# Which operand stands still: the router's product turned round in a fused attention and expert-mixing kernel

## The chip, the cores and the metric

One core of a Trainium2 chip runs the whole program in one launch. The metric is the device time of the launch in microseconds, as the median of several runs. All data are float32.

## The reference

Tokens come as 32 batches of 128, each with 1024 features. The block adds two gated branches to x:

```
x = x + tanh(g_xattn) * attention(layernorm(x), ctx, ctx)      # 16 heads x 4 superpositions
x = x + tanh(g_ffn)   * experts(layernorm(x))

experts(n):                                   # n: tokens x 1024
    logits = n @ router_weight.T + router_bias            # 64 experts
    scores = softmax(logits)
    w, idx = top_k(scores, 8)
    w_dense = w put back at idx, 0 elsewhere              # tokens x 64
    return n * w.sum() + w_dense @ expert_bias
```

The attention mixes the four superpositions of each head with a small matrix ahead of the scores, takes a softmax over the keys per superposition, and projects with Wo.

## The kernel before

Four stages follow one another. A short one builds constants. Two projection stages make keys and values, and then queries, and write them to DRAM as pairs of high and low parts. `output_weights_stage` turns Wo and the router's weights; the latter become `routerT`, eight chunks of 128 features x 64 experts. The last stage, `attention_output_stage`, takes about the second half of the time and holds the change.

That stage treats the 32 batches in units: sixteen steps a batch, and each step scores one unit of heads (`score`, L825), so that a batch has four quarters of four steps. All other work of a batch is laid out behind its scores at fixed distances, which the table `AT` writes out (L621 to L645). Each engine runs the same list of steps, and in each step does whatever is due; so in one step PE may score for batch b, do the softmax's second pass (`shift`, L849) for an earlier unit, add a part of the output projection of batch b-1 or b-2 (`project`, L897), and do a router step of batch b-3. Every engine's queue is in order.

SyncE issues all transfers. For each quarter it loads queries (L764) and keys (L769) of the next batch once `shift` has used the old ones; the last part to be issued is `k_lo`. Between the loads it places the row maxima (L778), once a batch it loads values (L797) and x (L783) and stores a finished batch (L787). The score at the head of a quarter waits for that quarter's load.

The router's steps of a batch, with their distance in steps from the batch's first score:

- `norm` 47, `turn_n` 48 and 50 (PE turns the normalised tokens, L910), `copy_n` 49 and 51 (ScalarE copies them to `xnT`, eight chunks of 128 features x 128 tokens, L1007).
- `route` 52 (L918): eight products with a chunk of `routerT` standing and a chunk of `xnT` moving. Even chunks go to partitions 0 to 63 of the bank pZ, odd ones to 64 to 127, so the logits stand by expert, in two halves that have still to be added.
- `copy_lt` 53 (ScalarE, L1013) copies them to SBUF, and `turn_l` 54 (PE, L924) turns them, so that they stand by token.
- `logits` 55 (VectorE, L1172 to L1174): adds the bias, adds the two halves, takes the maximum.
- `exp` 56 (ScalarE, L1017); `top` 57 (VectorE, L1180 to L1193): the eight largest, their sum, and the gated weights split in a high and a low part.
- `turn_w` 58 (PE, L928), `scale_n` 58 (VectorE, L1200), `copy_w` 59 (ScalarE, L1023).
- `mix` 60 and 62 (PE, L936): the weights times the experts' biases, half of the features each; `final` 61 and 63 (VectorE, L1207) adds them.

Distances count modulo sixteen within a batch's period: route is at step 4, turn_l at 6, logits at 7, top at 9, turn_w at 10, the two mixes at 12 and 14. PE does within a step: score, `turn_att` (L884), shift, project, weigh (L864), `turn_m` (L837), `turn_out` (L877), and then the router's steps. VectorE does the unit's maximum (L1108) first and the splits of the maxima (L1114) near the end of a step.

Of the kernel before, what the change touches and what calls it, by code (L numbers as in the profile page):

```python
# [17 lines left out]
ACT = mybir.ActivationFunctionType  # L18
AX = mybir.AxisListType

P = 128
# [3 lines left out]
E, TOP = 64, 8  # L25
KC = D // P
# [10 lines left out]
def wait(engine, semaphore, value):  # L37

    if not (isinstance(value, int) and value <= 0):
        engine.wait_ge(semaphore, value)  # L40
# [546 lines left out]
def attention_output_stage(nc, k, q_hi, q_lo, k_hi, k_lo, v, x, out):  # L587
# [28 lines left out]
    STEPS = ROUND * UB  # L616
    FILLS = 4
    Y_PERIOD = UB // halves
    CHAIN = 9

    AT = {"fill_v": tuple(1 + 2 * n for n in range(FILLS))}  # L621
    AT["turn_m"] = tuple(UQ * n + 5 for n in range(NQ))
# [10 lines left out]
    AT["turn_n"] = (AT["norm"] + 1, AT["norm"] + 3)  # L633
    AT["copy_n"] = (AT["norm"] + 2, AT["norm"] + 4)
    AT["route"] = AT["copy_n"][1] + 1
    AT["copy_lt"] = AT["route"] + 1
    AT["turn_l"] = AT["route"] + 2
    AT["logits"] = AT["turn_l"] + 1
    AT["exp"] = AT["logits"] + 1
    AT["top"] = AT["exp"] + 1  # L640
    AT["turn_w"] = AT["top"] + 1
# [8 lines left out]
    with ExitStack() as ctx:  # L650
        def sb(name, shape, dt=F32):
            return ctx.enter_context(nc.sbuf_tensor(f"at_{name}", shape, dt))
# [4 lines left out]
        def sem(name):  # L657
            return nc.alloc_semaphore(f"at_{name}")
# [14 lines left out]
        xnT = sb("xnT", [P, KC, P])  # L673
        stats = sb("stats", [P, halves, 6])
        mean_var = sb("mean_var", [P, 2])
        var_rstd = sb("var_rstd", [P, 2])
        logitT = sb("logitT", [P, P])
        logit = sb("logit", [P, 2, E])
        expo = sb("expo", [P, E])
        score_e = sb("score_e", [P, E])  # L680
        rest = sb("rest", [P, E])
# [28 lines left out]
        x_biased, projected, x1_done = sem("x_biased"), sem("projected"), sem("x1_done")  # L710
        stats_done, aggr_done, var_eps = sem("stats_done"), sem("aggr_done"), sem("var_eps")
        rstd_done, n_done, n_turned, n_copied = sem("rstd_done"), sem("n_done"), sem("n_turned"), sem("n_copied")
        lt_done, lt_copied, l_turned = sem("lt_done"), sem("lt_copied"), sem("l_turned")
        router_step = sem("router_step")
        neg_max, router_exp = sem("neg_max"), sem("router_exp")
        w_ready, w_turned, w_copied, mixed = sem("w_ready"), sem("w_turned"), sem("w_copied"), sem("mixed")
# [3 lines left out]
        def due(i, u, at):  # L720

            if (u - at) % UB:
                return None
            ahead = (u - at) // UB
            b = i * ROUND + ahead
            if isinstance(b, int) and not 0 <= b < B:
                return None
            return b, ahead % 2
# [88 lines left out]
        def _(pe):  # L817
# [95 lines left out]
            def route(b):  # L913

                pe.wait_ge(n_copied, (b + 1) * 2)
                for kc in range(KC):
                    part = kc % 2 * E
                    last = nc.tensor.matmul(pZ[part:part + E, 0:P], k.routerT[:, kc, :], xnT[:, kc, :],  # L918
                                            start=(kc < 2), stop=(kc >= KC - 2))
                last.then_inc(lt_done, 1)  # L920

            def turn_l(b):
                pe.wait_ge(lt_copied, b + 1)
                nc.tensor.transpose(pZ[:, 0:P], logitT[:, :], k.ident[:, :]).then_inc(l_turned, 1)  # L924

            def turn_w(b):
                pe.wait_ge(w_ready, (b + 1) * 3)
# [12 lines left out]
            def step(i, u):  # L940
                if d := unit_due(i, u, 0):
                    score(*d)
                for n in range(NQ):
                    if d := due(i, u, AT["turn_att"][n]):
                        turn_att(d[0], n)
                if d := unit_due(i, u, T_LAG):
                    shift(*d)
                for h in range(halves):
                    for part in range(Y_STEPS):
                        if d := due(i, u, AT["y"] + h * Y_PERIOD + part):  # L950
                            project(*d, h, part)
                for n in range(NQ):
                    if d := due(i, u, AT["weigh"][n]):
                        weigh(*d, n)
                for n in range(NQ):
                    if d := due(i, u, AT["turn_m"][n]):
                        turn_m(d[0], n)
                    if d := due(i, u, AT["turn_out"][n]):
                        turn_out(d[0], n)
                for h in range(halves):  # L960
                    if d := due(i, u, AT["turn_n"][h]):
                        turn_n(*d, h)
                if d := due(i, u, AT["route"]):
                    route(d[0])
                if d := due(i, u, AT["turn_l"]):
                    turn_l(d[0])
                if d := due(i, u, AT["turn_w"]):
                    turn_w(d[0])
                for h in range(halves):
                    if d := due(i, u, AT["mix"][h]):  # L970
                        mix(d[0], h)
# [3 lines left out]
        @block.scalar  # L975
        def _(act):
            def exponentials(U, u, b, s):

                act.wait_ge(shifted, U + 1)
                wait(act, summed, U - RING + 1)  # L980
                nc.scalar.activation(probT[u % RING][:, :, :], pT[u % 2][:, :, :], ACT.Exp).then_inc(exped, 1)  # L981

            def split_m(b, n):

                act.wait_ge(m_turned, b * NQ + n + 1)
                if not (isinstance(b, int) and b == 0 and n < 2):
                    act.wait_ge(m_in[(n - 2) % NQ], (b + n // 2) * (16 * MOVES))
                nc.scalar.activation(mT[n % 2][0][:, :], pR[0:2 * PAIRS * QC, 0, :], ACT.Copy).then_inc(m_hi, 1)

            def copy_out(b, n):  # L990

                act.wait_ge(summed, b * UB + (n + 1) * UQ)
                wait(act, out_turned, b * NQ + n - 1)
                nc.scalar.activation(outT[n % 2][:, :, :], pO[:, :, :], ACT.Copy).then_inc(out_copied, 1)

            def take_att(b, s, n):

                act.wait_ge(att_turned, b * NQ + n + 1)
                if n == 0:
                    wait(act, projected, (b - 1) * 2)  # L1000
                nc.scalar.activation(att[s][0][:, n * QC:(n + 1) * QC, :], pR[:, 0:QC, :], ACT.Copy).then_inc(att_hi, 1)

            def copy_n(b, h):
                act.wait_ge(n_turned, b * 2 + h + 1)
                if h == 0:
                    wait(act, lt_done, b)
                nc.scalar.activation(xnT[:, CH * h:CH * (h + 1), :], pZ[:, :].rearrange("p (c t) -> p c t", t=P),  # L1007
                                     ACT.Copy).then_inc(n_copied, 1)

            def copy_lt(b):  # L1010
                act.wait_ge(lt_done, b + 1)
                wait(act, l_turned, b)
                nc.scalar.activation(logitT[:, :], pZ[:, 0:P], ACT.Copy).then_inc(lt_copied, 1)  # L1013

            def router_exponentials(b):
                act.wait_ge(neg_max, b + 1)
                nc.scalar.activation(expo[:, :], logit[:, 1, :], ACT.Exp, bias=neg_top[:, 0:1],  # L1017
                                     accum_out=exp_sum[:, 0:1]).then_inc(router_exp, 1)

            def copy_w(b):  # L1020
                act.wait_ge(w_turned, b + 1)
                wait(act, mixed, 2 * b)
                nc.scalar.activation(wT[:, :], pZ[:, 0:P], ACT.Copy).then_inc(w_copied, 1)  # L1023

            def step(i, u):
                for n in range(NQ):
                    if d := due(i, u, AT["turn_att"][n]):
                        take_att(*d, n)
                for h in range(halves):
                    if d := due(i, u, AT["copy_n"][h]):  # L1030
                        copy_n(d[0], h)
                if d := due(i, u, AT["copy_lt"]):
                    copy_lt(d[0])
                if d := due(i, u, AT["copy_w"]):
                    copy_w(d[0])
                if d := unit_due(i, u, T_LAG):
                    exponentials(*d)
                if d := due(i, u, AT["exp"]):
                    router_exponentials(d[0])
                for n in range(NQ):  # L1040
                    if d := due(i, u, AT["copy_out"][n]):
                        copy_out(d[0], n)
                    if d := due(i, u, AT["turn_m"][n]):
                        split_m(d[0], n)

            rounds(act, step)
# [43 lines left out]
        def _(dve):  # L1090
# [77 lines left out]

            def logits(b):
                done = b * CHAIN  # L1170
                dve.wait_ge(l_turned, b + 1)
                link(nc.vector.tensor_tensor(logit[:, 0, :], pZ[:, 0:E], k.r_bias[:, :], ALU.add), done + 1)  # L1172
                link(nc.vector.tensor_tensor(logit[:, 1, :], pZ[:, E:2 * E], logit[:, 0, :], ALU.add), done + 2)
                nc.vector.tensor_reduce(neg_top[:, 0:1], logit[:, 1, :], AX.X, ALU.max, negate=True).then_inc(neg_max, 1)  # L1174

            def top_weights(b, s):

                done = b * CHAIN + 2
                dve.wait_ge(router_exp, b + 1)
                link(nc.vector.reciprocal(exp_sum[:, 1:2], exp_sum[:, 0:1]), done + 1)  # L1180
                link(nc.vector.tensor_scalar(score_e[:, :], expo[:, :], exp_sum[:, 1:2], None, ALU.mult), done + 2, apart=True)
# [128 lines left out]
```

## Time and profile before

| | us |
|---|---|
| median of 3 runs | 2472.15 |
| lowest and highest | 2471.71, 2478.36 |
| the profiled execution's own time | 2478.18 |
| its span from first to last instruction | 2476.4 |
| mean granted TensorE clock in it | 0.968 of 2.4 GHz |

Busy time in that span: PE 93%, its weight loads 81%, VectorE 46%, ScalarE 29%, GpSimd 7%. Busy times of PE are those of pipelined instructions and not a measure of its peak. Distances between starts are safer than durations. In the time lines a weight load (PEld) and its matmul (PE) are two rows; an f32 product shows as two of each, and one of the split format fp32r as one. A bracket at the end of a row gives the engine's idle time ahead of it and what ended it.

### The profile page before, as it was taken

To read this page: it belongs to the slowest core of one execution; us is meant where nothing else is said; L and a number is where in the kernel's file an instruction comes from. 1 tells how busy PE (TensorE), PEld (TensorE's weight loads), DVE (VectorE), ACT (ScalarE), POOL (GpSimd) and SP (SyncE) were. 2 spreads that over 40 slices of the span, in tenths; PEclk is the share of its full clock that TensorE was granted. 3 is DMA by queue.
4 is the path that set the end of the run, shared out by engine and by line. 5 is a ranking of instruction groups with operands and counts; after the bars stand their busy time and mean duration, and the time that the engine had idled before them with its cause. 6 is when DMAs were issued, how large, how long until landed. Compare 5 with 4: busy or idle time off the path is not lost. (4 is left out here: it accounts for less than half of the span.)

```text
span 2476.4 us, 49313 instructions
## 1 busy us (share of the span) xinstructions
PE 2311.6 (93%) x17708; PEld 1998.0 (81%) x17708; DVE 1151.2 (46%) x2462; ACT 723.1 (29%) x1476; POOL 171.8 (7%) x272
## 2 busy tenths in 40 slices
PE   5999999999999599999947999999999999999997
PEld 4899999999999578888836777788888888888885
DVE  4222122112111434434254666766676666766664
ACT  3111111011011211211123444444444444444442
POOL 0000000000000000000010111011101111111101
PEclk9999999999999899999966999999999999999998
DMA  4222222222221423334244455555555555555541
GB/s 137 89 100 86 85 101 85 84 102 85 82 104 69 145 74 139 137 116 156 102 149 118 122 140 133 134 133 134 141 134 133 144 139 142 130 140 135 140 113 52
DMA packets 196802, 289.93 MB, mean 117 GB/s; under 512 B 32560, under 2 KB 134960, under 8 KB 196720
## 3 DMA queue, kind: packets, MB, share of 16 engines
q1 hardware_dynamic: 196192, 287.45, 40.0%
q10 hardware_dynamic: 528, 1.34, 0.2%
q8 instruction: 56, 0.92, 0.2%
q14 instruction: 26, 0.21, 0.0%
HBM read 185.92 MB, written 100.66 MB: 116 GB/s over the span
## 5 line engine op out<-in xcount | busy, mean ns | idle before, releaser
L1108 DVE TENSOR_REDUCE at_nmax<-at_pS 128x4 f32<-128x512 f32 x512 | 350.1, 685 | 171.7 <-PE at_pS L825 170.8
L981 ACT ACTIVATE at_probT<-at_pT 128x512 f32<-128x512 f32 x512 | 305.8, 597 | 218.0 <-PE at_pT L849 208.1
L849 PE MATMUL at_pT<-at_qp,at_kbd 100*128 100x128 f32 x2048 | 306.5, 273 | 6.6 <-DMA at_qp<-at_mT_lo 6.6
L825 PE MATMUL at_pS<-at_kbd,at_qp 96*128 96x256 f32 x1024 | 245.0, 322 | 60.8 <-DMA at_kbd<-k_lo 57.3
L849 PEld LDWEIGHTS at_pT<-at_qp,at_kbd 100*128 100x128 f32 x2048 | 278.7, 195 | 9.5 <-DMA at_qp<-at_mT_lo 8.0
L825 PEld LDWEIGHTS at_pS<-at_kbd,at_qp 96*128 96x128 f32 x1024 | 175.6, 203 | 113.9 <-issue 48.9
L281 ACT ACTIVATE kv_st_hi<-kv_pO,kv_bias_t 128x256 fp32r<-128x256 f32 x128 | 60.9, 476 | 630.4 <-PE kv_pO L445 630.4
L355 DVE SCALAR_TENSOR_TENSOR kv_st_lo<-kv_pO,kv_bias_t,kv_st_hi 128x256 fp32r<-128x256 f32 x128 | 62.1, 485 | 297.2 <-ACT kv_st_hi L281 297.2
L373 DVE TENSOR_TENSOR kv_st_n<-kv_pO,kv_bias_n 128x512 f32<-128x512 f32 x64 | 44.3, 692 | 299.5 <-PE kv_pO L455 299.5
L897 PE MATMUL at_pY<-wo_hi,at_att_hi 128*128 128x512 f32 x512 | 147.5, 410 | 1.2 <-DVE at_xr L1138 1.2
L445 PE MATMUL kv_pO<-kv_actT_hi,kv_w_hi 128*128 128x256 f32 x1024 | 146.0, 285 | 1.5 <-DVE kv_actT_lo L348 1.5
L897 PE MATMUL at_pY<-wo_lo,at_att_hi 128*128 128x512 f32 x512 | 146.8, 409 | 0.0
L897 PE MATMUL at_pY<-wo_hi,at_att_lo 128*128 128x512 f32 x512 | 146.7, 408 | 0.0
L445 PE MATMUL kv_pO<-kv_actT_hi,kv_w_lo 128*128 128x256 f32 x1024 | 143.7, 283 | 0.0
L445 PE MATMUL kv_pO<-kv_actT_lo,kv_w_hi 128*128 128x256 f32 x1024 | 143.6, 283 | 0.0
L864 PE MATMUL at_pO<-at_probT,at_va 128*17 128x128 f32 x4096 | 141.0, 280 | 0.0
L445 PEld LDWEIGHTS kv_pO<-kv_actT_hi,kv_w_hi 128*128 128x128 f32 x1024 | 132.5, 191 | 2.9 <-DVE kv_actT_lo L348 1.7
L281 ACT ACTIVATE q_st_hi<-q_pO,q_bias_t 128x512 fp32r<-128x512 f32 x64 | 44.1, 689 | 306.3 <-PE q_pO L445 306.3
L445 PE MATMUL q_pO<-q_actT_hi,q_w_hi 128*128 128x512 f32 x512 | 131.3, 399 | 1.4 <-DVE q_actT_lo L348 1.4
L355 DVE SCALAR_TENSOR_TENSOR q_st_lo<-q_pO,q_bias_t,q_st_hi 128x512 fp32r<-128x512 f32 x64 | 48.0, 750 | 181.7 <-ACT q_st_hi L281 181.7
L445 PEld LDWEIGHTS kv_pO<-kv_actT_hi,kv_w_lo 128*128 128x128 f32 x1024 | 132.1, 192 | 0.0
L445 PEld LDWEIGHTS kv_pO<-kv_actT_lo,kv_w_hi 128*128 128x128 f32 x1024 | 131.9, 191 | 0.0
(135 smaller groups left out, 3612.0 us busy)
## 6 DMA issues: line engine op xcount, KB each, us to landing
at_qp<-q_hi SPq DMA_DIRECT2D x256, 128.0 KB, 3.0
at_kbd<-k_hi SPq DMA_DIRECT2D x512, 64.0 KB, 3.0
kv_x<-in_ctx_dram SPq DMA_DIRECT2D x32, 512.0 KB, 4.2
k_hi<-kv_st_hi SPq DMA_DIRECT2D x32, 512.0 KB, 2.8
k_lo<-kv_st_lo SPq DMA_DIRECT2D x32, 512.0 KB, 3.7
v_rows<-kv_st_n SPq DMA_DIRECT2D x32, 512.0 KB, 2.7
q_x<-in_x_dram SPq DMA_DIRECT2D x32, 512.0 KB, 8.1
q_hi<-q_st_hi SPq DMA_DIRECT2D x16, 1024.0 KB, 4.4
```

The costliest lines, as they stand in the source:

```text
L281: nc.scalar.activation(st_hi[h][:, :, c % CH, :].bitcast(F32R), pO[c % OB][:, 0:group].rearrange("p (b t) -> p b t", t=P), ACT.Identity, b ...
L355: nc.vector.scalar_tensor_tensor(out=st_lo[h][:, :, c % CH, :].bitcast(F32R), in0=pO[c % OB][:, 0:group].rearrange("p (b t) -> p b t", t=P ...
L373: nc.vector.tensor_tensor(st_n[t][:, h * BANK:(h + 1) * BANK], pO[j % OB][:, :], bias_n[:, h * BANK:(h + 1) * BANK], ALU.add).then_inc(res ...
L445: last = nc.tensor.matmul(pO[c % OB][:, 0:group], w_parts[0][a][:, kc, c * P:(c + 1) * P], actT[s][b][:, kc, :], start=(n == 0 and kc == 0 ...
L825: last = nc.tensor.matmul(pS[u % 2][:, 2 * j:2 * j + 2, :], qp[n][0:SR, q, c, :], kbd[n][0:SR, :, q, c, :], start=True, stop=True)
L849: last = nc.tensor.matmul(pT[u % 2][:, h, :], kbd[n][:, a, q, c, :], qp[n][:, q, c, :], start=True, stop=True)
L864: last = nc.tensor.matmul(pO[h * VW:h * VW + VC, g, :], va[s][:, u * UH + h, :], probT[u % RING][:, h, :], start=True, stop=True)
L897: last = nc.tensor.matmul(pY[:, :], att[s][a][:, kc, :], k.wo_parts[c][:, kc, h * BANK:(h + 1) * BANK], start=(n == 0), stop=(n == TERMS - 1))
L981: nc.scalar.activation(probT[u % RING][:, :, :], pT[u % 2][:, :, :], ACT.Exp).then_inc(exped, 1)
L1108: nc.vector.tensor_reduce(by_head[:, half * 2:half * 2 + 2, :, c], pS[u % 2][:, :, :].rearrange("p (j a) k -> p j a k", a=2), AX.X, ALU.ma ...
```

## The change

The two operands of the router's product change places. A chunk of `xnT` (128 features x 128 tokens) stands, and a chunk of `routerT` (128 x 64) moves; all eight chunks add up in one place, and the logits land by token. So the halves, the copy to SBUF, the turn and the second add are gone, and what follows route is due two steps earlier: logits at distance 53, exp 54, top 55, turn_w and scale_n 56, copy_w 57, mix 58 and 60, final 59 and 61.

```
-    AT["copy_lt"] = AT["route"] + 1
-    AT["turn_l"] = AT["route"] + 2
-    AT["logits"] = AT["turn_l"] + 1
+    AT["logits"] = AT["route"] + 1
...
-        logitT = sb("logitT", [P, P])
-        logit = sb("logit", [P, 2, E])
+        logit = sb("logit", [P, E])
...
                 for kc in range(KC):
-                    part = kc % 2 * E
-                    last = nc.tensor.matmul(pZ[part:part + E, 0:P], k.routerT[:, kc, :], xnT[:, kc, :],
-                                            start=(kc < 2), stop=(kc >= KC - 2))
-                last.then_inc(lt_done, 1)
-
-            def turn_l(b):
-                pe.wait_ge(lt_copied, b + 1)
-                nc.tensor.transpose(pZ[:, 0:P], logitT[:, :], k.ident[:, :]).then_inc(l_turned, 1)
+                    last = nc.tensor.matmul(pZ[:, 0:E], xnT[:, kc, :], k.routerT[:, kc, :],
+                                            start=(kc == 0), stop=(kc == KC - 1))
+                last.then_inc(routed, 1)
...
-            def copy_lt(b):
-                act.wait_ge(lt_done, b + 1)
-                wait(act, l_turned, b)
-                nc.scalar.activation(logitT[:, :], pZ[:, 0:P], ACT.Copy).then_inc(lt_copied, 1)
...
             def logits(b):
                 done = b * CHAIN
-                dve.wait_ge(l_turned, b + 1)
-                link(nc.vector.tensor_tensor(logit[:, 0, :], pZ[:, 0:E], k.r_bias[:, :], ALU.add), done + 1)
-                link(nc.vector.tensor_tensor(logit[:, 1, :], pZ[:, E:2 * E], logit[:, 0, :], ALU.add), done + 2)
-                nc.vector.tensor_reduce(neg_top[:, 0:1], logit[:, 1, :], AX.X, ALU.max, negate=True).then_inc(neg_max, 1)
+                dve.wait_ge(routed, b + 1)
+                link(nc.vector.tensor_tensor(logit[:, :], pZ[:, 0:E], k.r_bias[:, :], ALU.add), done + 1)
+                nc.vector.tensor_reduce(neg_top[:, 0:1], logit[:, :], AX.X, ALU.max, negate=True).then_inc(neg_max, 1)
```

The rest of the diff follows from this: the count of chained VectorE operations goes from 9 to 8, and the semaphore names change.

## Rows read from the trace of the kernel before

**Rows 1.** The page, busy us (share of the span) and instructions

```profile
PE 2311.6 (93%) x17708; PEld 1998.0 (81%) x17708; DVE 1151.2 (46%) x2462; ACT 723.1 (29%) x1476; POOL 171.8 (7%) x272
```

**Rows 2.** Time line of PE: start, length, what, idle before it

```profile
2003.73 0.50 PE L825 MATMUL at_pS<-at_kbd,at_qp 96*128 96x256 f32 x2 [0.32 <-DMA at_kbd<-k_lo]
...
2011.58 0.41 PE L825 MATMUL at_pS<-at_kbd,at_qp 96*128 96x256 f32 x2
...
2013.43 0.40 PE L825 MATMUL at_pS<-at_kbd,at_qp 96*128 96x256 f32 x2
...
2020.08 0.41 PE L825 MATMUL at_pS<-at_kbd,at_qp 96*128 96x256 f32 x2
...
2028.04 0.50 PE L825 MATMUL at_pS<-at_kbd,at_qp 96*128 96x256 f32 x2 [0.38 <-DMA at_kbd<-k_lo]
...
2037.88 0.50 PE L825 MATMUL at_pS<-at_kbd,at_qp 96*128 96x256 f32 x2 [0.32 <-DMA at_kbd<-k_lo]
...
2054.82 0.50 PE L825 MATMUL at_pS<-at_kbd,at_qp 96*128 96x256 f32 x2 [0.43 <-DMA at_kbd<-k_lo]
...
2055.78 0.46 PE L936 MATMUL at_pZ<-e_hi,at_wT 128*128 128x512 f32 x1
...
2056.31 0.40 PE L825 MATMUL at_pS<-at_kbd,at_qp 96*128 96x256 f32 x2
...
2090.09 0.50 PE L825 MATMUL at_pS<-at_kbd,at_qp 96*128 96x256 f32 x2 [0.73 <-DMA at_kbd<-k_lo]
```

**Rows 3.** Time line of the weight loads around route and turn_l

```profile
2004.18 0.52 PEld L849 LDWEIGHTS at_pT<-at_qp,at_kbd 100*128 100x128 f32 x4
2004.77 0.85 PEld L918 LDWEIGHTS at_pZ<-at_xnT,routerT 128*64 128x64 f32 x16
2005.80 0.30 PEld L825 LDWEIGHTS at_pS<-at_kbd,at_qp 96*128 96x128 f32 x2 [0.17 <-issue]
...
2009.74 0.14 PEld L924 LDWEIGHTS at_pZ<-ident,at_logitT 128*128 128x128 f32 x1
2009.85 0.30 PEld L825 LDWEIGHTS at_pS<-at_kbd,at_qp 96*128 96x128 f32 x2
```

**Rows 4.** Time line of weight loads, f32 products of the first stage (L411 moves one column)

```profile
62.36 1.86 PEld L405 LDWEIGHTS kv_pT<-C,kv_x 128*128 128x128 f32 x16 [1.12 <-DMA kv_x<-in_L_xattn_Wv_dram]
64.14 1.87 PEld L411 LDWEIGHTS kv_pO<-ones,kv_st_hi 128*128 128x128 f32 x16
65.93 0.30 PEld L414 LDWEIGHTS kv_pO<-kv_st_hi,ones 128*128 128x128 f32 x2
```

**Rows 5.** Time line of VectorE in the same batch

```profile
2008.30 0.28 DVE L1114 TENSOR_TENSOR at_mT_lo<-at_pR,at_mT_hi 16x128 fp32r<-16x128 f32 x1 [0.66 <-ACT at_mT_hi L988]
...
2011.28 0.21 DVE L1172 TENSOR_TENSOR at_logit<-at_pZ,r_bias 128x64 f32<-128x64 f32 x1
...
2014.47 0.15 DVE L1180 RECIPROCAL at_exp_sum<-at_exp_sum 128x1 f32<-128x1 f32 x1
...
2016.75 0.22 DVE L1193 TENSOR_TENSOR at_w_split<-at_kept,at_w_split 128x64 fp32r<-128x64 f32 x1
```

**Rows 6.** Time line of SyncE's queue: the first issues of two quarters' loads

```profile
2056.12 0.32 SPq L764 DMA_DIRECT2D at_qp<-q_hi  x1
...
2064.75 0.33 SPq L764 DMA_DIRECT2D at_qp<-q_hi  x1
```

**Rows 7.** Stretches: length, busy time of each engine, granted clock, DMA share, GB/s

```profile
40.00:64.00 24.00, 17.43 (x140) 15.93 (x139) 11.07 (x16) 9.99 (x17) 0.00 (x0) 1.00 0.58 174
1759.90:1763.30 3.40, 3.40 (x30) 2.91 (x33) 1.96 (x5) 0.98 (x3) 0.00 (x0) 0.50 0.51 128
2350.40:2357.10 6.70, 6.70 (x63) 5.49 (x62) 3.07 (x5) 1.86 (x4) 0.00 (x0) 0.50 0.41 117
```

**Rows 8.** Time line of PE ahead of the two stretches at half clock

```profile
1758.72 0.50 PE L825 MATMUL at_pS<-at_kbd,at_qp 96*128 96x256 f32 x2 [1.41 <-DMA at_kbd<-k_lo]
...
2349.89 0.50 PE L825 MATMUL at_pS<-at_kbd,at_qp 96*128 96x256 f32 x2 [1.62 <-DMA at_kbd<-k_lo]
```

More of the change, by code:

```diff
@@ L618, in attention_output_stage @@
     Y_PERIOD = UB // halves
-    CHAIN = 9
+    CHAIN = 8
     AT = {"fill_v": tuple(1 + 2 * n for n in range(FILLS))}
@@ L712, in attention_output_stage @@
         rstd_done, n_done, n_turned, n_copied = sem("rstd_done"), sem("n_done"), sem("n_turned"), sem("n_copied")
-        lt_done, lt_copied, l_turned = sem("lt_done"), sem("lt_copied"), sem("l_turned")
+        routed = sem("routed")
         router_step = sem("router_step")
@@ L964, in step @@
                     route(d[0])
-                if d := due(i, u, AT["turn_l"]):
-                    turn_l(d[0])
                 if d := due(i, u, AT["turn_w"]):
@@ L1005, in copy_n @@
                 if h == 0:
-                    wait(act, lt_done, b)
+                    wait(act, routed, b)
                 nc.scalar.activation(xnT[:, CH * h:CH * (h + 1), :], pZ[:, :].rearrange("p (c t) -> p c t", t=P),
                                      ACT.Copy).then_inc(n_copied, 1)
-            def copy_lt(b):
-                act.wait_ge(lt_done, b + 1)
-                wait(act, l_turned, b)
-                nc.scalar.activation(logitT[:, :], pZ[:, 0:P], ACT.Copy).then_inc(lt_copied, 1)
             def router_exponentials(b):
                 act.wait_ge(neg_max, b + 1)
-                nc.scalar.activation(expo[:, :], logit[:, 1, :], ACT.Exp, bias=neg_top[:, 0:1],
+                nc.scalar.activation(expo[:, :], logit[:, :], ACT.Exp, bias=neg_top[:, 0:1],
                                      accum_out=exp_sum[:, 0:1]).then_inc(router_exp, 1)
@@ L1031, in step @@
                         copy_n(d[0], h)
-                if d := due(i, u, AT["copy_lt"]):
-                    copy_lt(d[0])
                 if d := due(i, u, AT["copy_w"]):
@@ L1170, in logits @@
                 done = b * CHAIN
-                dve.wait_ge(l_turned, b + 1)
-                link(nc.vector.tensor_tensor(logit[:, 0, :], pZ[:, 0:E], k.r_bias[:, :], ALU.add), done + 1)
-                link(nc.vector.tensor_tensor(logit[:, 1, :], pZ[:, E:2 * E], logit[:, 0, :], ALU.add), done + 2)
-                nc.vector.tensor_reduce(neg_top[:, 0:1], logit[:, 1, :], AX.X, ALU.max, negate=True).then_inc(neg_max, 1)
+                dve.wait_ge(routed, b + 1)
+                link(nc.vector.tensor_tensor(logit[:, :], pZ[:, 0:E], k.r_bias[:, :], ALU.add), done + 1)
+                nc.vector.tensor_reduce(neg_top[:, 0:1], logit[:, :], AX.X, ALU.max, negate=True).then_inc(neg_max, 1)
             def top_weights(b, s):
-                done = b * CHAIN + 2
+                done = b * CHAIN + 1
                 dve.wait_ge(router_exp, b + 1)
```

## The prediction

> **What bounds the kernel now.** The page's busy shares come first: PE is busy for nearly the whole span and no other engine for half of it [rows 1]. The change touches only the attention stage, which is 32 batches of sixteen steps after a start-up, so the next view is the time line of PE there, read at one place only: the score matmul (L825) that opens each quarter of a batch, because that is where PE meets the loads that SyncE issues [rows 2]. I call the four windows between these scores q0 to q3 (steps 0-3, 4-7, 8-11, 12-15). In batch 20 and the start of 21 the score starts give q1 = 2011.58 - 2003.73 = 7.85 us, q2 = 8.50, q3 = 7.96, q0 = 9.84, and the brackets say what ended each. The scores at steps 4, 12 and 0 can wait for the last key block (k_lo); the one at step 8 shows no wait. Read: q1 is pure PE work, so whatever lengthens it lengthens the batch. q2 has a floor of 8.50 us of PE work and on top a wait that is 0, 0.43 and 0.73 us in three batches, 0.39 on average. q0 and q3 end on a landing.
>
> Why they do is on SyncE's queue [rows 6]. The load for the next batch's quarter 0 starts at 2056.12, 1.30 us after q3's opening score; from there SP works through this load, v, the maxima and x, and only then, at 2064.75, starts the load that ends q0. This run begins with a shift matmul early in q3, so PE work later in q3 and in q0 hides under it.
>
> **The change, part by part.** A route runs at step 4, in q1, for 29 batches while scores run (52 steps after its batch begins, so in the windows of batches 3 to 31); three more fall in the drain.
>
> *Route, now.* Its sixteen weight loads have 64 columns, in two halves of the array [rows 3]. The shift's four loads before it begin at 2004.18; at the 0.112 us per 128-column load worked out below they need 0.45, so route may start at 2004.63, and the next score's load starts at 2005.80. Route with the changes of array layout around it takes 1.17 us.
>
> *Route, after.* Still sixteen instructions (eight f32 products, two each), but each needs a full 128-column f32 load and moves 64 columns. The trace has no such shape in this stage; at full clock it has both neighbours [rows 4]: sixteen f32 loads of 128x128 with 128 moving columns take 64.14 - 62.36 = 1.78 us, and sixteen with one moving column take 65.93 - 64.14 = 1.79. The ends agree, so the load paces both (0.112 us each) and 64 columns lie between: 1.79 us. No layout change is left around it. Route: +0.62 us.
>
> The Trainium skill speaks against this exchange too: "TensorEngine Tiling (Array Packing)", Performance Considerations, advises making a moving side of 64 or fewer columns stationary and tiling the columns twofold, for up to 2x; taken at its limit, undoing it would add 1.17 us instead of 0.62, some 16 us more in all. The rows agree with its direction and give about half of that limit.
>
> *turn_l and copy_lt.* The turn's load costs PE 0.11 us (2009.74 to 2009.85) [rows 3] in q1. So q1 gains 0.62 - 0.11 = +0.51 us. The ScalarE copy and the second VectorE add cost nothing before: PE has a step and more of other work between route and what needs the logits. Without scores to feed, in the drain, they do count.
>
> *Everything after route comes two steps earlier.* No DMA is issued by these steps, and the store and the x load that wait for their last ones are reached by SP later than they are ready. On the engines:
> - logits goes from step 7 to 5. VectorE idles 0.66 us there before its split of the maxima [rows 5]; one 64-column add (0.21 us in the row) and a reduce of the same size, about 0.45 us together, fit. Nothing gained or lost; without that gap the maxima, and SP behind them, would come that much later.
> - top (the twelve small VectorE operations) goes from step 9 to 7, turn_w from 10 to 8. This is the new wait. VectorE ends step 7's maximum at about 2011.3, and the chain from the reciprocal to the last split takes 2014.47 to 2016.97, 2.50 us [rows 5]. Put at 2011.28, where logits now begins, it ends at 2013.78. PE would reach turn_w where step 9's score now starts, at 2013.43 [rows 2], less 0.11 for the turn that is gone: 2013.32. So PE stands 0.46 us, with the signal say 0.50, and queued behind turn_w is step 9's score, and with it all that PE feeds. Before, turn_w came after the whole of step 10. Bounds: 0 if VectorE gets there sooner, 0.7 if the later maximum is held up as well.
> - mix 0 goes from step 12 (q3) to step 10 (q2). It costs 2056.31 - 2055.78 = 0.53 us [rows 2]. Its cover was q3's slack; q2 has none after the stall.
> - mix 1 and both final adds stay within windows that have room: the first final add is followed by most of step 11 and by step 12's score before mix 1 needs its bank.
>
> *The sum.* q2 becomes 8.50 + 0.53 + 0.50 = 9.53 us of PE work; the waiting q2 that I saw ends at 8.50 + 0.73 and a little, so the landing is covered now. Against 8.50 + 0.39 that is +0.64. q3 loses 0.53 us of PE work, but the landing holds it; q0 hangs on the same SP run, so I take 0 for both. Per batch 0.51 + 0.64 = 1.15 us, times 29 = 33 us. The drain at the end has three routes, each longer, while copy, turn and an add drop out of the last one's chain; I take 0, with 2 us either way (three times 0.62 is the bound above). The profiled execution took 2478.18 us, so 2511; it lies 6.0 above the median of the runs shown, of which the two stretches at 1.2 GHz explain most (3.40 and 6.70 us at half clock, so up to 5.1 lost) [rows 7]. From the median 2472.15 the same sum gives 2505 us.
>
> **The rivals.**
> 1. *Route is paced by its moving side.* Then sixteen instructions of 64 columns cost no more than today's halves of 128 columns (0.85 us of the 1.17 [rows 3]); with the turn gone q1 falls by up to 0.43, less where it meets the landing of its load (q3, whose load starts alike, met it at 7.96). I take 0.3; 0.64 of q2 remains: +0.34 x 29 = 10, 2482 us. Against it: a moving side of one column and one of 128 cost the same [rows 4]. The Trainium skill's "TensorE: Matmul & The Clock Gate", Back-to-back issue gap, counts about 60 cycles (25 ns) for any moving side up to 64 columns; by that rule route would take 0.4 us and the time would be this rival's 2482, as the landing holds q1 all the same. The trace disagrees: 112 ns at one column. Chance 0.04.
> 2. *No stall at turn_w.* VectorE is through in time and q2 is 9.03: +0.14, in all 0.65 x 29 = 19, 2491 us. For it: 0.46 us is a small difference of long chains. Chance 0.17.
> 3. *The loads give it back, and the time does not rise.* With more PE time per batch, q3 falls to its PE floor (7.96 less its wait of 0.38, less mix 0: 7.0) and q0 to 9.84 - 0.32 = 9.5; that returns up to 1.3 us per batch, more than the 1.15, and the time is 2472 - 4 = 2468 us. It decides from where q3's load and SP's run after it get 1 us shorter. Against it: that run starts on a PE event inside q3 and then has no pause, so time won before q3 doesn't reach it. Chance 0.07, mostly in part, near 2475.
> 4. *The clock.* Both stretches at 1.2 GHz [rows 7] begin 1.2 and 0.5 us after a score at step 4 that had waited 1.41 and 1.62 us [rows 8], with route under way or next. Route will do its work longer and with fewer moving columns; if the clock fell in ten batches more, at 1.7 to 3.4 us each, 25 us come on top: 2530 us. Against it: 24 us full of loads and products like those of [rows 4] ran at 2.4 GHz throughout [rows 7]. Chance 0.08.
>
> **How the numbers follow.** The forecast, slower by both q1 and q2, has 0.64; its own range is 2496 to 2515 (the stall between 0.2 and 0.7, the drain, early batches whose windows ran longer already). I say 2505. For 8 in 10 the range takes in rival 2 and the edge of rival 4: 2487 to 2524. Within 0.3% (about 7 us, what a measurement of this kernel can tell) lie most of rival 3 and a little of rivals 1 and 2: 0.09; faster 0.03; slower 0.88.
>
> **What the profile of the changed kernel would show.** Route: sixteen loads in about 1.8 us and no gap before the next score. q1: 8.4 us, still without a wait at step 8. PE idle ahead of turn_w, released by VectorE, about 0.4 us in most batches. q2: about 9.5 us with the wait at step 12 gone; q0 and q3 as before. Wrong it would be if route's loads came closer than 0.112 us, if turn_w showed no wait, or if q0 and q3 shrank with waits at steps 0 and 4 gone.

## The result, and the profile after

The changed kernel is slower: 2520.76 us median (2515.73 to 2543.82, 4 runs) against 2471.93 (2470.23 to 2478.36, 4 runs). The ratio is 1.0212, with a 95% interval of 1.0157 to 1.0267. On two more chips, beside other kernels, it was 1.0197 (1.0147 to 1.0246) and 1.0168 (1.0135 to 1.0201). The profiled execution took 2521.83 us, 43.7 more than the one of before.

The page of the changed kernel, busy times and granted clock in 40 slices, answers to [rows 1]:

```profile
PE 2346.9 (93%) x17676; PEld 2036.5 (81%) x17676; DVE 1143.9 (45%) x2430; ACT 716.1 (28%) x1444; POOL 171.6 (7%) x272
...
PEclk9999999999999799999957999999999999999998
```

The shares say nothing: PE is at 93% in both. The time line of PE in one batch does; it answers to [rows 2]. The line numbers are those of the changed kernel: score is L822, route L914, turn_w L920, mix L928.

```profile
2018.92 0.50 PE L822 MATMUL at_pS<-at_kbd,at_qp 96*128 96x256 f32 x2 [0.65 <-DMA at_kbd<-k_lo]
...
2029.41 0.50 PE L822 MATMUL at_pS<-at_kbd,at_qp 96*128 96x256 f32 x2 [0.96 <-DMA at_kbd<-k_lo]
...
2030.37 1.95 PE L914 MATMUL at_pZ<-routerT,at_xnT 128*128 128x64 f32 x16
...
2037.77 0.40 PE L822 MATMUL at_pS<-at_kbd,at_qp 96*128 96x256 f32 x2
...
2040.26 0.33 PE L920 MATMUL at_pZ<-ident,at_w_split 128*128 128x128 f32 x1 [0.48 <-DVE at_w_split L1175]
...
2045.30 0.48 PE L928 MATMUL at_pZ<-e_hi,at_wT 128*128 128x512 f32 x1
...
2047.46 0.41 PE L822 MATMUL at_pS<-at_kbd,at_qp 96*128 96x256 f32 x2
...
2055.26 0.50 PE L822 MATMUL at_pS<-at_kbd,at_qp 96*128 96x256 f32 x2 [0.70 <-DMA at_kbd<-k_lo]
```

Read the windows from the scores that open a quarter: q0 = 2029.41 - 2018.92 = 10.49, q1 = 8.36, q2 = 9.69, q3 = 7.80 us. The wait at step 12 is gone, mix 0 stands in q2, and ahead of turn_w there is a new wait of 0.48 us for VectorE. Route's weight loads, the answer to [rows 3]:

```profile
2029.87 0.52 PEld L846 LDWEIGHTS at_pT<-at_qp,at_kbd 100*128 100x128 f32 x4
2030.31 1.87 PEld L914 LDWEIGHTS at_pZ<-routerT,at_xnT 128*128 128x128 f32 x16
2032.10 0.30 PEld L822 LDWEIGHTS at_pS<-at_kbd,at_qp 96*128 96x128 f32 x2
```

From route's first load to the next score's load it is 1.79 us, as in [rows 4], and no gap is left on either side: 2030.31 is four loads of 0.11 after 2029.87. VectorE in the same batch, the answer to [rows 5]:

```profile
2034.10 0.22 DVE L1156 TENSOR_REDUCE at_neg_top<-at_logit 128x1 f32<-128x64 f32 x1
2034.60 0.28 DVE L1097 TENSOR_TENSOR at_mT_lo<-at_pR,at_mT_hi 16x128 fp32r<-16x128 f32 x1 [0.28 <-ACT at_mT_hi L978]
...
2037.59 0.15 DVE L1162 RECIPROCAL at_exp_sum<-at_exp_sum 128x1 f32<-128x1 f32 x1
...
2039.98 0.22 DVE L1175 TENSOR_TENSOR at_w_split<-at_kept,at_w_split 128x64 fp32r<-128x64 f32 x1
```

logits fits into the gap ahead of the split of the maxima and leaves 0.28 us of it. top runs from 2037.59 to 2040.20, and turn_w follows at 2040.26.

The windows over 28 batches, worked out from the starts of all 1024 score matmuls in each trace (batches 3 to 30; "undisturbed" leaves out those in which the clock fell), in us:

| | q0 | q1 | q2 | q3 | batch |
|---|---|---|---|---|---|
| before, undisturbed (26) | 10.37 | 7.93 | 8.88 | 7.81 | 34.99 |
| after, undisturbed (21) | 10.33 | 8.36 | 9.61 | 7.69 | 35.99 |
| before, all | 10.42 | 8.09 | 8.85 | 7.80 | 35.16 |
| after, all | 10.49 | 9.03 | 9.58 | 7.71 | 36.81 |

So the undisturbed batch gained 1.00 us, 28 us in all; but the mean over all batches gained 1.65, 46 us. The 18 us between the two are put down to the clock. In this stretch it fell seven times (44.4 us at 1.2 GHz) where it fell twice before (10.2 us, [rows 7]); half of the 34.2 us more at half clock is 17 us. The start and the drain took 2.6 us less, and 28 + 18 - 2.6 is the 43.7 us between the two executions. Two of the stretches, columns as in [rows 7]:

```profile
1476.40:1483.20 6.80, 6.80 (x53) 5.75 (x53) 2.51 (x6) 2.27 (x6) 0.00 (x0) 0.50 0.40 112
1845.00:1851.80 6.80, 6.80 (x55) 5.85 (x54) 2.54 (x7) 2.23 (x6) 0.00 (x0) 0.50 0.41 116
```

And the time line of PE around the first, the answer to [rows 8]:

```profile
1473.91 0.51 PE L822 MATMUL at_pS<-at_kbd,at_qp 96*128 96x256 f32 x2 [0.86 <-DMA at_kbd<-k_lo]
...
1474.87 2.24 PE L914 MATMUL at_pZ<-routerT,at_xnT 128*128 128x64 f32 x16
...
1485.38 0.40 PE L822 MATMUL at_pS<-at_kbd,at_qp 96*128 96x256 f32 x2
```

A wait of 0.86 us, route, and near its end the clock halves: q1 is 11.47 us instead of 8.36, 3.1 us lost. Six of the seven falls begin like this, in step 4 behind waits of 0.86, 1.25, 1.28, 1.53, 1.61 and 1.87 us; one is at step 0.

### The profile page after: what moved, and what is told of

The parts are those of the page before. It is cut to its first block and busy times, and to the rows that moved or that the text cites. A ratio compares the mean times of both kernels' runs of the same rounds, so it can differ in the third digit from the quotient of the medians.

```text
span 2520.0 us, 49130 instructions
## 1 busy us (share of the span) xinstructions
PE 2346.9 (93%) x17676; PEld 2036.5 (81%) x17676; DVE 1143.9 (45%) x2430; ACT 716.1 (28%) x1444; POOL 171.6 (7%) x272
## 5 line engine op out<-in xcount | busy, mean ns | idle before, releaser
L822 PE MATMUL at_pS<-at_kbd,at_qp 96*128 96x256 f32 x1024 | 248.7, 327 | 62.7 <-DMA at_kbd<-k_lo 60.1
L846 PEld LDWEIGHTS at_pT<-at_qp,at_kbd 100*128 100x128 f32 x2048 | 284.1, 199 | 5.6 <-DMA at_qp<-at_mT_lo 4.6
L822 PEld LDWEIGHTS at_pS<-at_kbd,at_qp 96*128 96x128 f32 x1024 | 179.3, 207 | 102.0 <-issue 34.4
```

Of the source, the lines that this page charges most:

```text
L822: last = nc.tensor.matmul(pS[u % 2][:, 2 * j:2 * j + 2, :], qp[n][0:SR, q, c, :], kbd[n][0:SR, :, q, c, :], start=True, stop=True)
L846: last = nc.tensor.matmul(pT[u % 2][:, h, :], kbd[n][:, a, q, c, :], qp[n][:, q, c, :], start=True, stop=True)
```

## The experiments

Each was timed beside the kernel before on its own chip. The chips differ (the kernel before had medians of 2473.7, 2483.7 and 2484.1 us on them), so ratios are compared. "Falls" are those between the first scores of batch 3 and the end of batch 31's, in the profiled execution.

**1. The steps behind route at their old distances.**

```
-    AT["logits"] = AT["route"] + 1
+    AT["logits"] = AT["route"] + 3
```

> The product stays turned round; logits, exp, top, turn_w, scale_n, the mixes and the final adds go back to their old distances. If the stall at turn_w and mix 0 in q2 are what q2 gained (theory A), q1 keeps 8.36 us, q2 falls from 9.6 to between 8.5 and 8.9, turn_w has no wait and the undisturbed batch is about 35.0 us as in the kernel before; some 29 us come off the changed kernel's 2521, so about 2492, with the clock falling in as many batches as now. Rival: what q2 wins is lost in waits for the loads, and the time stays near 2520.

Measured: 2488.11 us, ratio 1.0060 (1.0037 to 1.0083). Undisturbed, the windows are 10.35, 8.36, 8.51 and 7.63, a batch 34.85 us, and turn_w has no wait. The clock fell five times (30.7 us), four of them at step 4. So the whole of q2's gain came from moving the steps forward. The longer route, with turn_l gone, costs q1 0.43 us and takes q2's wait away in return, and the undisturbed batch is no longer than before. What is left over the kernel before fits the clock: half of the 20.5 us more at half clock is 10 us, and the two profiled executions lie 9.9 us apart.

**2. turn_w one step later.**

```
-    AT["turn_w"] = AT["top"] + 1
+    AT["turn_w"] = AT["top"] + 2
```

> The changed kernel with turn_w one step later (57 instead of 56), and with it copy_w, the mixes and the final adds. If the wait for VectorE at turn_w costs about 0.4 to 0.5 us a batch, q2 falls to about 9.1 us and the time by some 14 us to 2507. Rival: q2 does not move because mix 0 alone holds it at 9.6: 2520.

Measured: 2500.90 us, ratio 1.0116 (1.0090 to 1.0142). q2 falls from 9.61 to 8.99 and turn_w has no wait. The profiled execution, at 2492.16 us the shortest of the four, has two falls of 6.8 us, at step 4 behind waits of 1.18 and 1.71 us. Its time line of PE at steps 9 and 10:

```profile
2053.80 0.40 PE L822 MATMUL at_pS<-at_kbd,at_qp 96*128 96x256 f32 x2
...
2056.66 0.27 PE L920 MATMUL at_pZ<-ident,at_w_split 128*128 128x128 f32 x1
2056.69 0.48 PE L822 MATMUL at_pS<-at_kbd,at_qp 96*128 96x256 f32 x2
```

So 0.62 us of q2 is the stall with what follows from it, and 8.99 - 8.51 = 0.48 us, against experiment 1, is mix 0.

**3. Route at the end of step 3, ahead of the wait.**

```
-    AT["route"] = AT["copy_n"][1] + 1
+    AT["route"] = AT["copy_n"][1]
-    AT["logits"] = AT["route"] + 1
+    AT["logits"] = AT["route"] + 2
```

> The changed kernel with route one step earlier, at the end of step 3, so that PE does it instead of waiting for the load at step 4; the rest stays at its distances. Undisturbed, q0 goes from 10.4 to about 11.3 and q1 from 8.36 to the landing of its load at about 7.7, so a batch stays at about 36 us. If the clock falls because a long wait is followed by route (theory B), it now falls in two batches or fewer and the time is about 2500. Rival: route alone, by its long loads and few moving columns, lets the clock fall wherever it stands: five or more batches at half clock, about 2520.

Measured: 2497.97 us, ratio 1.0095 (1.0069 to 1.0121). Undisturbed, q0 is 11.14, q1 7.67, q2 9.14 and q3 7.71, a batch 35.66. The clock fell three times for 3.4 us each, once more than expected, but never at route and never at step 4: one fall is at step 0 behind a wait of 1.68 us and two at step 8, where the waits now are, behind 1.58 and 2.13 us. Twelve waits of 0.87 to 1.16 us at step 8, with no route behind them, brought no fall. The same loads with the same 64 columns, but with PE busy ahead of them, let it fall nowhere in this profile, and against the rival the time did not stay at 2520. Its time line of PE:

```profile
2052.82 1.89 PE L914 MATMUL at_pZ<-routerT,at_xnT 128*128 128x64 f32 x16
2054.52 0.48 PE L822 MATMUL at_pS<-at_kbd,at_qp 96*128 96x256 f32 x2
```

The score behind route has no wait left.

**4. More moving columns for the same loads.**

```
-                    last = nc.tensor.matmul(pZ[:, 0:E], xnT[:, kc, :], k.routerT[:, kc, :],
+                    wide = 2 if kc < KC - 1 else 1
+                    last = nc.tensor.matmul(pZ[:, 0:wide * E], xnT[:, kc, :],
+                                            k.routerT[:, kc:kc + wide, :].rearrange("p c e -> p (c e)"),
```

> The changed kernel with 128 instead of 64 moving columns in seven of the eight products (two neighbouring chunks of the router's weights; the second half of the result is not used). If weight loads pace route, its sixteen loads still take 1.8 us and q1 stays at 8.36. If few moving columns let the clock fall (theory C), it falls in two batches or fewer and the time is about 2503; if it does not depend on them, five or more batches and about 2520.

Measured: 2505.11 us, ratio 1.0130 (1.0107 to 1.0153). The windows are those of the changed kernel (10.44, 8.35, 9.58, 7.61). Twice the moving columns cost nothing; the clock fell twice, for 3.4 us each, behind waits of 1.83 us at step 4 and 1.74 us at step 0.

**5. The changed kernel again, beside another set of kernels.** No edit.

> The changed kernel once more, on the chip of the runs beside it. If the falls of the clock are its own, it shows again 2515 to 2540 us, spread over 10 us or more, with four or more falls of 6.8 us at step 4 and a mean clock of 0.956 to 0.967. Rival: the falls belonged to the chip or the hour of the first runs; then about 2505 with a clock of 0.97.

Measured: 2529.44 us, ratio 1.0197 (1.0147 to 1.0246); seven falls, 47.8 us at half clock, six of them at step 4 behind waits of 1.07 to 1.58 us. So they do not belong to the first chip alone.

**6. and 7. Narrow and wide on one chip.** The changed kernel, and the edit of experiment 4.

> The changed kernel on the same chip as the wide one beside it: about 1.02 times the kernel before, four or more falls of the clock at step 4 in the profile.

> The changed kernel with 128 moving columns in seven of eight products, beside the one with 64. If the moving columns decide how easily the clock falls (theory C), it is 1.012 to 1.014 times the kernel before, some 15 us below the kernel beside it; falls come only behind waits of 1.36 us and more at step 4 or 0. If the first pair of runs differed by the chip alone, both show the same ratio.

Measured: 2526.18 us, ratio 1.0168 (1.0135 to 1.0201), with 64 columns; 2508.12, ratio 1.0100 (1.0062 to 1.0139), with 128. Span and mean granted clock of the two profiled executions, narrow and then wide:

```profile
core 0: 2525.6 us, clock 0.962
```

```profile
core 0: 2508.5 us, clock 0.972
```

The narrow kernel's six falls make 44.4 us at half clock, the wide one's single fall 3.4. Half of the difference is 20 us; 18 us lie between the medians. Over the four runs of each, the mean granted clock is 0.962 to 0.965 with 64 columns and 0.968 to 0.972 with 128. The wide kernel came out 2 to 4 thousandths below the ratio expected; its one fall is at step 4 behind a wait of 1.94 us, and 14 waits of 0.86 to 1.35 us there brought none. Its route is unchanged:

```profile
2058.62 1.87 PEld L915 LDWEIGHTS at_pZ<-routerT,at_xnT 128*128 128x128 f32 x16
2060.40 0.30 PEld L822 LDWEIGHTS at_pS<-at_kbd,at_qp 96*128 96x128 f32 x2
```

**8. Both repairs: old distances and 128 columns.**

> The turned product with 128 moving columns and the steps behind it at their old distances: all that the change added to PE is then route's longer weight loads. If q2 and the clock are understood, a batch takes 34.9 us, the clock falls in at most two batches, and the time is 2470 to 2478 us, the same as the kernel before. Rival: the wide moving side or the clock cost something by themselves; then it stays at 2488, as with 64 columns at the old distances.

Measured: 2485.70 us beside 2483.67, ratio 1.0008 (0.9989 to 1.0026): no difference from the kernel before. The undisturbed batch takes 35.04 us. The expectation of at most two falls missed: there were six, mostly of 3.4 us (27.3 in all), at waits of 1.40, 1.49, 1.62, 1.73, 2.24 and 3.08 us ahead of step 4; the falls at the last two began within the wait and lasted 6.8 us. This execution took 2498.52 us, the longest of ten, and nine of its 29 waits ahead of step 4 reached 1.36 us, against five and three in the two profiles of experiments 5 and 9, on the same chip. Why they were longer is not shown. No profile of the kernel before is from this chip; its runs there had mean clocks of 0.962 to 0.970.

**9. The old route done twice.**

```
-                for kc in range(KC):
+                for n in range(2 * KC):
+                    kc = n % KC
```

> The kernel before, with the eight products of route done twice over (same result): PE gets about 0.85 us more work in q1, dense and in its old form. If q1 is pure PE work and a longer q1 takes the wait out of q2, q1 is 8.7 us, q2 falls from 8.9 to about 8.5, and the batch gains 0.85 - 0.37, about 0.5 us: 2488 us. If dense moving columns keep the clock up, it falls in two batches or fewer. Rivals: q2's wait stays, and the time is 2498; or any longer route makes the clock fall, five batches or more and 2500.

Measured: 2491.96 us, ratio 1.0028 (1.0004 to 1.0051). Undisturbed q1 is 8.74, q2 8.57, a batch 35.44; one fall of 3.4 us. So a longer q1 does take q2's wait away, and a dense route as long as the new one doesn't bring the falls. The time rose by 8 us, where 14 were expected and the longer batch alone makes 13 (28 times 0.45); what gave back the rest is not shown. Its ten runs had mean clocks of 0.966 to 0.972, those of the kernel before beside it 0.962 to 0.970.

**10. x and the store issued by ScalarE.** On the kernel before: both transfers leave SyncE's list, with `AT["load_x"] = 27` and `AT["store"] = 64` on ScalarE's.

> The kernel before, its route unchanged; the transfers of x and of the finished batch are issued by ScalarE (x at distance 27, the store at 64) instead of by SyncE between two loads. If q0 and q2 are long because SyncE issues these two just ahead of the load that ends the window, q0 falls from 10.4 to about 9.6, its PE floor, and q2 from 8.9 to 8.5: 1.1 us a batch, 2440 us, faster than both kernels. Rival: the landings are late by the traffic alone, whoever issues it, and the time stays within 0.3% of 2473.

Measured: 2496.49 us, ratio 1.0053 (1.0032 to 1.0074): a miss. q0 and q2 fell as expected, to 9.34 and 8.61, but q3 rose to 9.18. Its time line, ScalarE's issue and then PE at step 13:

```profile
1994.09 0.35 ACTq L1012 DMA_DIRECT2D at_xr<-in_x_dram  x1
...
1998.15 0.66 PE L839 MATMUL at_pT<-at_qp,at_kbd 100*128 100x128 f32 x4 [1.62 <-DMA at_qp<-at_mT_lo]
```

x went out while SyncE issued the last of the row maxima, which are 4 KB transfers, and shift waited 1.62 us for these; it waited so at step 13 of each of the 29 batches, 1.57 us on average. The undisturbed batch is no longer than before (35.04 us). The loss fits the clock: it fell twelve times, 41.0 us in all, every time behind one of these waits (1.41 to 2.14 us), with the old route and far from it. The first of them, PE and then the stretch, columns as in [rows 7]:

```profile
1460.08 0.66 PE L839 MATMUL at_pT<-at_qp,at_kbd 100*128 100x128 f32 x4 [1.79 <-DMA at_qp<-at_mT_lo]
...
1461.60:1465.00 3.40, 3.40 (x20) 2.83 (x13) 0.88 (x2) 1.34 (x3) 0.00 (x0) 0.50 0.84 240
```

**11. Only x, at a better place.** The same with `AT["load_x"] = 32` and the store left on SyncE.

> The kernel before with only the transfer of x issued by ScalarE, at distance 32 (step 0), after the maxima that shift needs; the store stays where it was. If SyncE's run ahead of the load that ends q0 is what makes q0 long, that load is issued 0.8 us earlier, q0 falls from 10.4 to 9.6 us and shift at step 13 no longer waits for the maxima, as it did when x went out at distance 27: 0.7 us a batch, 20 us less than the kernel before (ratio 0.992). Rival: the traffic of x delays the same load as before, and the ratio is within 0.3% of 1.

Measured: 2473.66 us beside 2484.08, ratio 0.9962 (0.9935 to 0.9988): the only version faster than both kernels. Shift's wait at step 13 is gone (one of 0.27 us is left). The load that ends q0 is issued 0.64 us earlier behind q3's opening score (medians of 27 batches, 10.26 and 9.62 us), but q0 fell by 0.30 us only, to 10.07. So part of q0's length is SyncE's run; whether the traffic of x takes back the rest no run separates. The profiled execution took 2485.00 us, above the median, and its clock fell four times (30.7 us), at waits of 1.54 to 3.19 us ahead of step 4. It has the old route.

## Why the prediction was right or wrong

**Route's price: right.** 1.79 us for sixteen full loads, paced by the load with one to 128 columns moving; experiments 4 and 7 show it with 128 beside the changed kernel's 64. The Trainium skill ("TensorE: Matmul & The Clock Gate", LDWEIGHTS) makes a load's time go with its columns, for 128 of them an estimate of 128 / 1.2 = 107 ns; the trace agrees, with 112. The 25 ns that rival 1 quotes from the Trainium skill (the same page, Back-to-back issue gap) are given there for a matmul without its load, so the 112 ns of these rows are no disagreement with that page, although I called them one. Rival 1 is out. q1 came to 8.36 us, as forecast.

**turn_w and mix 0: right in place, a little small.** The wait is 0.48 us in the batch shown and 0.36 on average, with VectorE named as the releaser. I had 0.50 for the stall and 0.53 for mix 0; experiments 1 and 2 gave 0.62, with what follows from the wait, and 0.48. q2 came to 9.61 instead of 9.53. Rival 2 is out.

**q0 and q3: right.** They stayed within 0.12 us. Rival 3 is out: the two windows gave back 0.16 us together and not up to 1.3.

**Undisturbed sum: somewhat large.** 1.00 us a batch instead of 1.15: q1 gained 0.43 for 0.51, since its mean before was 7.93 and not the 7.85 of the one batch that I read; q2 gained 0.73 for 0.64; and q3 and q0 gave back 0.16 between them. Over 29 batches that is 29 us for 33. That this is too large, and that the start and the drain took 2.6 us less, hides a part of the miss that follows.

**The clock: wrong.** The step that failed is the one in which the sum left the clock as it was, a term of nothing. Rival 4 did name it, but with a chance of 0.08 and as an alternative to the other terms, while it comes on top of them. Five falls more (seven against two), 3.6 us each, added 18 us. With them the time lies near the upper end of the range: 2520.76 us as a median, while the ratio of 1.0212 on the median that I started from would be 2524.6, just outside. The rows were there [rows 7, 8], and I read them as two accidents.

What brings the falls: first, it is not that PE waits more. The waits ahead of step 4 are 0.85 us on average before and 0.86 after, and four and five of the 29 reach 1.36 us. What follows them differs. Of the waits ahead of step 4 in batches 3 to 31 that began at full clock, so many had a fall within them or in the two steps behind:

| wait | route with 64 moving columns (5 profiles) | with 128 (3) | old route (3) |
|---|---|---|---|
| 0.86 to 1.35 us | 9 of 51 | 0 of 33 | 0 of 27 |
| 1.36 us and more | 14 of 23 | 8 of 20 | 7 of 12 |

(64: the changed kernel's three profiles and experiments 1 and 2; 128: experiments 4, 7 and 8; old: the kernel before and experiments 9 and 11.) The bounds are the shortest waits that had a fall, so they were chosen from the data; but the second was written down ahead of experiment 7, and held there. The falls also last longer: all 23 with 64 columns took 6.8 us or more; of the eight with 128, six took 3.4 us, and the two that began within a wait 6.8.

So falls behind long waits happen in every kernel, the old route's too, and far from route in experiment 10. What the change added are falls behind shorter waits, and falls that last longer. In all these profiles a fall behind a wait below 1.36 us came only where route stood right behind the wait with full loads and 64 moving columns: experiment 3 took the wait away from ahead of route, experiments 4 and 7 the narrow moving side, and experiment 9 has the length without either, and in none of them did a fall follow a wait below 1.36 us. The Trainium skill ("TensorE: Matmul & The Clock Gate", HAM oscillation) tells of a kernel whose clock fell again at each wait for a DMA; here too the falls stand at waits for a DMA, but at some of them only, 14 of 23 of the longer ones with 64 columns. Open stays why many waits of the same length brought no fall (1.36 and 1.37 us in the changed kernel), and what exactly the clock responds to.

## What to carry to other kernels

In f32, with a small side of 64 and a large one of 128, letting the small one stand, in two halves of the array, was the cheaper way for route: 1.17 us against 1.79. Loads were paid by standing columns, and moving columns under them were free up to 128. A step that is "one dependency shorter" should not for that reason be scheduled earlier; what it is now due against (here VectorE's queue, and a window without slack) decides. And where the profile shows the clock falling behind a wait even twice in 29 batches, a change to PE's work just there needs a term for the clock in the sum.

## What the runs showed of the hardware that I had not expected

Doubling the moving columns of seven in eight products made a kernel 18 us faster on the same chip (2526.18 to 2508.12), although no window got shorter by more than 0.03 us and q0 was even 0.25 us longer: what it won is the clock, with 3.4 us at half clock in the profile instead of 44.4. And with a 512 KB transfer issued by ScalarE while SyncE issued 4 KB ones, shift waited for the latter in every batch, 1.57 us on average, where it hardly ever waited before. With x sent at another place, and the store back with SyncE, one wait of 0.27 us was left. That the traffic of x held the small transfers up is the likely reading; no run separates it from the other move.
